# Sorted expert mixture: best two experts by maxima, bf16 flags and one-hot rows, two return queues; keys laid out ahead of queries

### What does this kernel compute?

```python
# causal self-attention of layer 1, 16 heads of 8
q, k, v = heads(x @ Wq), heads(x @ Wk), heads(x @ Wv)
scores = where(causal, -inf, einsum('bhqd,bhkd->bhqk', q, k) * rel_emb[clip(|i-j|, 0, 16)])
ctx = softmax(scores / sqrt(8)) @ v
# ... linear cross-attention ...
# mixture of layer 1: 1024 tokens, 8 experts, best 2 of each token
conf = sigmoid(x @ conf_w.T + conf_b) * wealth
top, idx = top_k(conf, 2)                 # of equals, the lower index
share = softmax(top)
y_e = down_e @ (silu(gate_e @ x) * (up_e @ x))     # inner width 512
x = x + sum over the two of share * y_idx
```

### Which lines change?

The mixture's best two experts are found by a maximum, a test for equality and a tie-break by a falling row (`down`), twice, in place of all comparisons. The flags, the triangle `earlier`, the row `count`, the one-hot matrices and what they are multiplied with are bf16. The row number is multiplied as two parts (chunk less tile, lane less lane) and the share as three bf16 parts, and their sums are added afterwards. POOL makes one of the two parts and copies `earlier` and `count` to bf16. The twenty matmuls of ones ahead of the tiles go, and others are put ahead of the flags (3, 3 and 14), ahead of the row product (14) and ahead of the share product (8). The first expert weights are copied ahead of the shares, and ACT runs one Silu early. ACT's queue carries half of the return from `routed` and half of the output. In the attention, keys are projected, split and stacked ahead of queries, ACT makes the key heads 2 and 3 of batch element 0 in POOL's place, and the ones ahead of the scores are 8 for 20. Declarations, and the constants, are left out here.

```diff
@@ -53,7 +53,7 @@
 ACT_STEPS = ["a_q"]
-ROUTE_DVE = ["f_z", "f_sel", "f_bs", "f_mine", "f_own", "f_rows", "f_part", "f_share"]
+ROUTE_DVE = ["f_z", "f_sel", "f_bs", "f_where", "f_mine", "f_rows", "f_own", "f_part", "f_share"]
 ROUTE_PE = ["f_tot", "f_pos", "f_row", "f_parts"]
@@ -313,18 +325,19 @@
-                        sp.wait_ge(p_high[b], 2)
+                        sp.wait_ge(p_high[b], 1)
+                        if b:
+                            sp.wait_ge(p_pair, 2)
+                            sp.wait_ge(p_head, QH * (j + 1) - 2)
+                        stack(kreps[:, j], 0, khigh, d_k)
+                        stack(kreps[:, j], 2, khigh, d_k)
+                        sp.wait_ge(p_low[b], 1)
+                        stack(kreps[:, j], 1, klow, d_k)
+                        sp.wait_ge(p_high[b], 3)
                         stack(reps[:, b, j], 0, qhigh, d_q)
                         stack(reps[:, b, j], 1, qhigh, d_q)
-                        sp.wait_ge(p_high[b], 3)
-                        if b:
-                            sp.wait_ge(p_head, QH * (j + 1))
-                        stack(kreps[:, j], 0, khigh, d_k)
-                        stack(kreps[:, j], 2, khigh, d_k)
-                        sp.wait_ge(p_low[b], 2)
+                        sp.wait_ge(p_low[b], 3)
                         stack(reps[:, b, j], 2, qlow, d_q)
-                        sp.wait_ge(p_low[b], 3)
-                        stack(kreps[:, j], 1, klow, d_k)
             if stages > 5:
@@ -333,12 +346,9 @@
                 for b in both:
-                    for k in range(2):
-                        at = (k * B + b) * T
-                        sp.dma_start(back[:, b, k], routed[at:at + T].rearrange("(c p) d -> p c d", p=P)).then_inc(d_back[b], 16)
-            for b in both:
-                sp.wait_ge(x_ready[b], stages)
-                sp.dma_start(out[b].rearrange("(c p) d -> p c d", p=P), x[:, b]).then_inc(d_out, 16)
+                    fetch_back(sp, b, 0)
+            sp.wait_ge(x_ready[0], stages)
+            sp.dma_start(out[0].rearrange("(c p) d -> p c d", p=P), x[:, 0]).then_inc(d_out, 16)
             sp.wait_ge(d_out, 16 * B)
@@ -422,6 +432,8 @@
                             pool.wait_ge(d_k[b][i // QH], 16 * 3)
+                        if b == 0 and i // 2 == 1:
+                            continue
                         if b and i % 2 == 0:
@@ -440,8 +452,13 @@
                     pool.wait_ge(xn_ready[b], 6 * NC)
+                pool.tensor_copy(earlier[:, :], C["earlier"])
+                pool.tensor_copy(count[:, :], C["count"]).then_inc(v_ones, 1)
                 pool.dma_start(tokens.rearrange("(q p) d -> p q d", p=P), xn[:, :, :, :].rearrange("p b c d -> p (b c) d")).then_inc(d_tok, 16)
                 pool.wait_ge(d_tok, 16)
+                pool.wait_ge(f_where, after("f_where"))
+                pool.tensor_tensor(mine[:, :, 1], where[:, :, :], off_lane[:, :].unsqueeze(2).broadcast_to([P, 2 * NQ, TILES]),
+                                   ALU.mult).then_inc(f_lanes, 1)
                 pool.wait_ge(f_rows, after("f_rows"))
@@ -516,10 +533,14 @@
                     act.wait_ge(p_ps[b], 1)
+                    act.activation(khigh[:, b], ps[:, NC * b + 2], ACT.Copy).then_inc(p_high[b], 1)
+                    act.wait_ge(p_ps[b], 2)
                     act.activation(qhigh[:, b, QS], ps[:, NC * b + 1], ACT.Copy, scale=float(HD) ** -0.5).then_inc(p_high[b], 1)
                     act.activation(qhigh[:, b, QA], ps[:, NC * b + 1], ACT.Copy, scale=scale[:, 0:1]).then_inc(p_high[b], 1)
-                    act.wait_ge(p_ps[b], 2)
-                    act.activation(khigh[:, b], ps[:, NC * b + 2], ACT.Copy).then_inc(p_high[b], 1)
+                act.wait_ge(d_k[0][0], 16 * 3)
+                for i in (2, 3):
+                    act.activation(khead[:, i], kreps[:, 0].bitcast(F32), ACT.Copy, scale=C["rowhead"][0:KR, i:i + 1])\
+                        .then_inc(p_pair, 1)
@@ -562,6 +583,7 @@
                 act.activation(other[:, :], second[:, :], ACT.Exp).then_inc(f_eb, 1)
+                act.activation(warmed[:, :], second[:, :], ACT.Silu)
@@ -577,6 +599,12 @@
                     act.activation(sg[:, k % 2], ps[:, 2 * (k % 2)], ACT.Silu).then_inc(t_s, 1)
+                for i in range(YB):
+                    act.wait_ge(d_y[i], 16 * ((TILES - 1 - i) // YB + 1))
+                for b in both:
+                    fetch_back(act, b, 1)
+                act.wait_ge(x_ready[1], stages)
+                act.dma_start(out[1].rearrange("(c p) d -> p c d", p=P), x[:, 1]).then_inc(d_out, 16)
@@ -914,18 +942,19 @@
                 link(dve.tensor_tensor(lg_, lg_, each(R["fw"]), ALU.mult))
-                compare(lg_)
-                equal(lg_)
-                lower_equal()
-                rank_of()
-                chosen().then_inc(f_sel, 1)
-                for k in range(2):
-                    last = dve.tensor_scalar(ranked[:, k], rank_, float(k), None, ALU.is_equal)
-                link(last)
-                link(dve.tensor_tensor(slotted[:, 1], lg_, ranked[:, 1], ALU.mult))
-                dve.tensor_reduce(top, lg_, AX.X, ALU.max)
-                link(dve.tensor_reduce(second[:, :], slotted[:, 1], AX.X, ALU.add))
+                def best(v, at, largest):
+                    link(dve.tensor_reduce(largest, v, AX.X, ALU.max))
+                    link(dve.tensor_tensor(ranked[:, at], v, spreadout(largest), ALU.is_equal))
+                    link(dve.tensor_tensor(slotted[:, at], ranked[:, at], each(C["down"]), ALU.mult))
+                    link(dve.tensor_reduce(part[:, :], slotted[:, at], AX.X, ALU.max))
+                    link(dve.tensor_tensor(ranked[:, at], slotted[:, at], spreadout(part[:, :]), ALU.is_equal))
+                best(lg_, 0, top)
+                link(dve.scalar_tensor_tensor(exps_, ranked[:, 0], BIG, lg_, ALU.mult, ALU.add))
+                best(exps_, 1, second[:, :])
+                dve.tensor_tensor(picked[:, :, :], ranked[:, 0], ranked[:, 1], ALU.add).then_inc(f_sel, 1)
                 dve.tensor_tensor(second[:, :], second[:, :], top, ALU.subtract).then_inc(f_bs, 1)
@@ -940,33 +969,31 @@
                                        lg_.unsqueeze(1).broadcast_to([P, 2, NQ, E]), ALU.mult))
-                link(dve.tensor_reduce(sorted_[:, :], slotted_, AX.X, ALU.add))
-                dve.tensor_tensor(value[:, :], C["owner"], sorted_[:, :], ALU.subtract)
-                link(dve.tensor_copy(sorted_i[:, :], sorted_[:, :]))
+                link(dve.tensor_reduce(left[:, :], slotted_, AX.X, ALU.add))
+                link(dve.tensor_copy(sorted_i[:, :], left[:, :]))
+                dve.tensor_scalar(tile_i[:, :], sorted_i[:, :], 7, None, ALU.arith_shift_right)
                 link(dve.tensor_scalar(inside_i[:, :], sorted_i[:, :], P - 1, None, ALU.bitwise_and))
+                dve.tensor_copy(tile_of[:, :], tile_i[:, :])
                 link(dve.tensor_copy(inside[:, :], inside_i[:, :]))
-                link(dve.tensor_tensor(sorted_[:, :], sorted_[:, :], inside[:, :], ALU.subtract))
-                link(dve.tensor_tensor(where[:, :, :], over_tiles(sorted_[:, :]), over_tokens(C["tiles"]), ALU.is_equal))
-                dve.tensor_tensor(mine[:, 0], where[:, :, :], over_tiles(value[:, :]), ALU.mult).then_inc(f_mine, 1)
+                dve.tensor_tensor(off_tile[:, :], C["chunk"], tile_of[:, :], ALU.subtract)
+                dve.tensor_scalar(off_lane[:, :], inside[:, :], C["lane"], None, ALU.subtract)
+                dve.tensor_tensor(where[:, :, :], over_tiles(tile_of[:, :]), over_tokens(C["tiles"]), ALU.is_equal).then_inc(f_where, 1)
+                dve.wait_ge(f_where, after("f_where"))
+                dve.tensor_tensor(mine[:, :, 0], where[:, :, :], over_tiles(off_tile[:, :]), ALU.mult).then_inc(f_mine, 1)
+                dve.wait_ge(v_ones, 3)
                 for i in range(2 * NQ):
-                    dve.tensor_scalar(place[:, i], C["count"], inside[:, i:i + 1], None, ALU.is_equal).then_inc(f_put, 1)
-                link(dve.scalar_tensor_tensor(begun[:, :, :], first[0:1, 1:E].unsqueeze(1).broadcast_to([1, TILES, E - 1]), float(P),
-                                              C["tiles"][0:1].unsqueeze(2).broadcast_to([1, TILES, E - 1]), ALU.mult, ALU.is_le))
+                    dve.tensor_scalar(place[:, i], count[:, :], inside[:, i:i + 1], None, ALU.is_equal).then_inc(f_put, 1)
+                dve.wait_ge(f_row, after("f_row"))
+                link(dve.tensor_tensor(row_f[:, :], C["spare"], ps[:, 6, TILES:2 * TILES], ALU.subtract))
+                link(dve.scalar_tensor_tensor(to_row[:, :], ps[:, 6, 0:TILES], float(P), row_f[:, :], ALU.mult, ALU.add))
+                dve.tensor_scalar(from_row[:, :], to_row[:, :], NQ * P - 1, None, ALU.bitwise_and).then_inc(f_rows, 1)
+                link(dve.tensor_tensor(begun[:, :, :], first[0:1, 1:E].unsqueeze(1).broadcast_to([1, TILES, E - 1]),
```

(110 more changed lines are left out.)

### What did one profiled run look like?

How to read it: one execution, slowest core, us unless ns; L and a number is a source line. 1 busy time by engine, 2 the same in 40 slices (tenths; PEclk the granted TensorE clock), 3 DMA queues, 4 the chain that set the end, 5 groups by cost and what they waited for, 6 DMA issues and landing times. The chain is left out here.

```text
span 405.6 us, 8365 instructions
## 1 busy us (share of the span) xinstructions
PE 358.1 (88%) x3124; PEld 288.2 (71%) x3124; DVE 272.8 (67%) x597; ACT 183.0 (45%) x473; POOL 152.0 (37%) x168
## 2 busy tenths in 40 slices
PE   7999799898999989999999999787468999999960
PEld 4595477666888557778887788544468789999950
DVE  4866799867455568888899888677545045565532
ACT  2541467713820238998898889411000043323210
POOL 5205999942000249734400000042101237767630
PEclk9999899987899999999999999999555699999995
DMA  7300000000000065620000000294100001111105
GB/s 224 139 2 0 2 2 2 2 0 2 1 2 0 2 142 131 143 55 2 2 2 2 2 2 2 64 366 194 53 1 0 26 15 47 52 44 51 45 30 155
DMA packets 11927, 20.34 MB, mean 50 GB/s; under 512 B 2192, under 2 KB 6800, under 8 KB 11760
## 3 DMA queue, kind: packets, MB, share of 16 engines
q1 hardware_dynamic: 10128, 15.86, 13.0%
q0 software_dynamic: 1616, 3.54, 2.8%
q10 hardware_dynamic: 144, 0.41, 0.4%
HBM read 12.53 MB, written 2.56 MB: 37 GB/s over the span
## 5 line engine op out<-in xcount | busy, mean ns | idle before, releaser
L533 ACT ACTIVATE probT<-ps,snm 128x512 f32<-128x512 f32 (+3 forms) x128 | 66.4, 530 | 14.2 <-DVE snm L835 14.1
L358 POOL TENSOR_SCALAR vare<-mv 128x4 f32<-128x4 f32 x12 | 2.8, 230 | 137.8 <-DVE mv L598 137.8
L1257 PE MATMUL ps<-khead,reps 96*128 96x368 f32 (+4 forms) x224 | 50.8, 326 | 3.5 <-POOL khead L427 1.0
L835 DVE TENSOR_REDUCE snm<-ps 128x2 f32<-128x512 f32 (+2 forms) x64 | 51.2, 821 | 1.7
L1257 PEld LDWEIGHTS ps<-khead,reps 96*128 96x128 f32 x224 | 38.0, 195 | 12.3 <-ACT probT L533 6.1
L1385 PE MATMUL ps<-xgT,wt 128*128 128x128 f32 x368 | 44.9, 275 | 0.3 <-ACT xgT L570 0.3
L1278 PE MATMUL ps<-cst,probT 128*128 128x128 f32 x320 | 44.2, 276 | 1.0 <-DVE probT L845 0.4
L427 POOL TENSOR_TENSOR khead<-kreps,cst 96x512 fp32r<-96x512 f32 x32 | 32.3, 1039 | 30.5 <-PE ps L1257 21.5
L1385 PEld LDWEIGHTS ps<-xgT,wt 128*128 128x128 f32 x368 | 42.9, 192 | 0.5 <-ACT xgT L570 0.5
L450 POOL DMA_INDIRECT xg<-tokens,from_row x23 | 25.1, 1091 | 40.4 <-DVE from_row L962 26.1
L470 ACT ACTIVATE xnT<-ps 128x512 f32<-128x512 f32 x12 | 7.1, 597 | 69.6 <-PE ps L1023 69.6
(11 more groups left out here) (227 smaller groups left out, 724.2 us busy)
## 6 DMA issues: line engine op xcount, KB each, us to landing
wall<-in_fgu SPq DMA_DIRECT2D x8, 512.0 KB, 8.1
reps<-qhigh SPq DMA_DIRECT2D x16, 128.0 KB, 2.3
wall<-in_fdn SPq DMA_DIRECT2D x8, 256.0 KB, 8.4
w<-in_w SPq DMA_DIRECT2D x1, 1024.0 KB, 9.4
kreps<-xnTh SPq DMA_DIRECT2D x16, 64.0 KB, 2.0
reps<-qlow SPq DMA_DIRECT2D x8, 128.0 KB, 2.4
back<-routed SPq DMA_DIRECT2D x4, 256.0 KB, 3.7
cst<-in_cst SPq DMA_DIRECT2D x1, 541.0 KB, 6.9
```

Source lines behind the costliest of these rows:

```text
L533: last = act.activation(sprob[:, par, j, at:at + w], ps[:, 2 * par + j, at:at + w], ACT.Exp, bias=snm[:, par, m + j:m + j + 1], accum_out= ...
L835: last = dve.tensor_reduce(snm[:, par, m:m + 2], two[:, :, at:at + w], AX.X, ALU.max, negate=True)
L1257: return pe.matmul(dst[:, to:to + k1 - k0], reps[:, b, pair // 2, v, c * P:(c + 1) * P], khead[:, i_, k0:k1], **flags)
```

### How fast was the old version?

| | before |
|---|---|
| median of three runs | 408.43 us |
| the profiled execution | 407.75 us |
| its span in the profile | 405.6 us |
| PE busy | 358.1 us (88%) |
| DVE busy | 272.8 us (67%) |
| ACT busy | 183.0 us (45%) |
| POOL busy | 152.0 us (37%) |
| causal attention, first and last score matmul begin | 149.5 us, 253.3 us |
| router matmuls end, first layer of the first tile begins | 288.3 us, 325.95 us |
| last tile of the mixture ends on PE | 390.64 us |

### What happened to the run time?

The kernel now needs 3.8% less time.

The changed kernel took 393.6 us, the median of four runs (390.8 to 394.85), against 408.33 us for the kernel before, also of four runs (407.9 to 409.92). The ratio is 0.9623 with a 95% interval of 0.9561 to 0.9685.

A forecast was written before the change was run, and what follows sets the result against it. The prediction took the chain of waits between router and first tile, with PE at 1.2 GHz, as the main bound. Gains of 15 us there, 2 us at the attention and 1 us from queues sum to 18: 390.5 us, between 385 and 398.

The forecast's parts named there:

- this stretch: Between router and first tile, where PE and DVE alternate on the chain of waits: 15 us net gain.
- the price of a pass: Router to first tile: 0.218 us per pass at 1.2 GHz; 48 bf16 passes take 10.5 us, half at full clock.
- the work of DVE between the products: Splitting shares into three parts and copying weights ahead of them puts about 3 us before the last product.
- The maxima: Choice of experts: more small DVE operations replace five wide ones, saving about half a microsecond.
- ones can hold the clock: Ones before the router's narrow matmuls, where the clock was still 0.98, may well hold it; no separate size given.
- The new ones: Between router and first tile they can hold PE back: none at full clock, up to about 5 us at 1.2 GHz.
- The 23 tiles should run as before: The 23 tiles behind the stretch from router to first tile: no change in time.
- The attention's head start: First scores: low keys land about 2 us earlier and ACT takes over one pair of heads; 2 us gain.
- The two queues: End of kernel: the 4.41 us return and the output split over two queues give about 1 us.
- The way to the slower side: Gaps after the row product leave about ten tiles at half speed; kernel ends near 415 us; chance of slower 0.03.

### Why the prediction came out right on the time, and which steps missed

The main cause of the outcome is the bf16 operands between the router and the first tile. With them alone undone the changed kernel took 403.67 us instead of 393.6. In the profile the stretch from the last layer norm to the first tile falls from 42.4 to 24.6 us. The kernels with single edits compare so:

| kernel | last layer norm to first tile |
|---|---|
| before | 42.4 us |
| before, without the twenty ones | 36.7 us |
| before, with the ones moved as in the change | 36.0 us |
| changed, operands back in fp32 | 36.6 us |
| changed, without its new ones | 25.1 us |
| changed | 24.6 us |

So 5.7 us come from the twenty matmuls of ones that stood ahead of the first tile, and 12.0 us from bf16, measured with the split parts kept, so that the cost of splitting is not in it. The 0.1 us that is left over comes from everything else together (maxima in place of comparisons, new ones, split shares, reordered copies), where gains and costs cancel. This rest is the difference between two kernels that differ in several things at once, so what each of these is worth isn't shown by a run.

bf16 is not the only way to part of this gain. With the ones alone moved, and the operands fp32 as before, the kernel took 399.6 us for 407.84 by the medians, and 395.8 us in its two fastest executions. The missing twenty ones are worth 5 us of that, so the moved ones gave some 3 to 7.5 us more there. In its profiled execution, which took 403.6 us, the clock was lost as the fp32 passes began, hence the 36.0 us of the table. In the changed kernel the same ones gave nothing that the times show.

Point by point:

- The forecast was 390.5 us, between 385 and 398; measured were 393.6. It put 15 us on this stretch, 2 us on the attention, 1 us on the end, and had the tiles run as before.
- That the stretch sets the end, and that fewer passes and the missing twenty ones shorten it, was right. The stretch gave 17.8 us for 15. Two of its terms were mis-sized, in opposite directions. One is the price of a pass: it was taken as 0.218 us at 1.2 GHz, or half of that at full clock, 10.5 or 5.2 us for 48 passes. Measured were 0.55 us for totals and positions, 2.56 for the row product and 0.73 for the share product, 3.84 us in all, and of these the 2.56 wait for DVE. The same products took 21.0 us before, so they saved 17.2 us where the forecast's prices give 10.5 or 15.8. The other is the work of DVE between the products: the forecast put 3 us more before the last one and nothing more before the row product. Measured were 4.6 us more before the last (6.2 us for 1.6) and 1.3 us more before the row product (4.7 us for 3.4). That 15 us came as near as it did is partly luck, as these two misses cancel in part. The maxima saved half a microsecond, as forecast: from the router to the flags' first pass it is 4.9 us for 5.5. A bf16 pass took about 0.045 us. The Trainium skill, in "TensorE: Matmul & The Clock Gate", section "Weight-path perf modes — Fast Weight Load (FWL) and DoubleRow", says that a faster weight load is used for 128 weights whose type isn't FP32 and measures about twice the speed. The trace agrees: at full clock a weight load took 192 ns in the router, whose operands are fp32, and 96 ns in the totals. In the chain of waits the sixteen fp32 passes of the router, as narrow as the totals' 8 columns, took 1.70 us at full clock, 0.106 us each, and the eight bf16 passes of the totals 0.34 us, 0.043 us each. That is somewhat more than twice.
- The forecast reasoned that ones can hold the clock, and that this matters for the gain. The first half is right: the router's sixteen passes took 1.70 us in place of 3.23 in the chain of waits, at a clock of 1.00. The second isn't: without the new ones the kernel took 391.43 us. Once the passes are bf16, the clock has little left to act on: at 0.50 totals and positions took 0.63 us and the share product 1.1, at 1.00 they took 0.55 and 0.7 us. And the router's quicker passes gained nothing in the end, as the ones ahead of them made them begin later: from the last layer norm to the totals it was 8.8 us with the ones and 8.9 without. What remained, 0.5 us on the stretch, doesn't show in the time.
- The new ones were said to hold PE back by nothing at full clock and by up to 5 us at 1.2 GHz. They held it back by nothing: the row product began 5.3 us after the totals in the changed kernel and in the one without them.
- "The 23 tiles should run as before" missed by 3.4 us. The first tile's first layer took 3.17 us for 2.05, since the clock was 0.50 when it began, and later waits for gathers grew from 0.6 to 1.8 us and one for copied weights added 0.7 us. The half-speed first tile came back when the twenty ones alone were taken out of the kernel before (2.99 us), so the ones had bought about 1 us with their 5.7.
- The attention's head start was there: POOL began on the low keys 6.5 us after the layer norm for 8.9, where 2 us were forecast, and the first scores began 8.7 us after it for 11.1. In the profile none of it reached the end. The first two groups of scores now come back to back, the third has to wait for the exponentials of the first, and PE stands idle for 1.98 us. The clock then falls to 0.50 for some 7 us, and eight transposes that took 1.05 us take 1.92. With twenty ones ahead of the scores instead of eight the clock fell too. The prediction's step, that an earlier low key is 2 us of time, left out this second wait. By the times of the attention's part alone (0.9934 of the kernel before) it isn't all lost, so how much it is worth stays open between 1 and 4 us.
- The two queues gave 0.6 us for 1: from the first issue of the return to the last block's landing 5.3 us for 5.9.
- The way to the slower side, about ten tiles at half speed, did not come: only the first tile was slow.

### What carries over to other kernels?

Where narrow matmuls stand in a chain with short vector work, count the passes and look at the operands' type before the clock: exact bf16 parts cut both the number of passes and the price of each, and a product that took 7 us took 0.7. Count the splitting too: with the copies that were moved ahead it put 6 us more of vector work between the products. Matmuls of ones in such waits keep the clock up but need to be shown to pay; here they gave some 3 to 7.5 us while the passes were fp32 and nothing that the times show once they were bf16, and twenty of them just ahead of the tiles cost 5.7 us to buy 1. Starting a pipeline's first stage earlier gains only as far as the second stage is ready, and an idle engine behind the head start can cost its clock.

### What did the runs show of the hardware?

- The narrowest bf16 passes hardly depend on TensorE's clock, wider ones do: eight passes of 8 columns took 0.34 us in the changed kernel at a granted clock of 1.00 and 0.35 us at 0.50 in the kernel without the new ones, sixteen of 69 columns 0.72 and 1.11 us. fp32 passes nearly double: 16 of 8 columns took 1.70 us at 1.00 and 3.23 us at 0.50, 0.106 and 0.202 us each. Their width hardly counts: 32 of 69 columns took 7.10 us at 0.50, 0.22 us each, and 32 of 23 columns 7.02 us.
- The sixteen one-hot rows of 128x128 took DVE 3.22 us in fp32 in the kernel before, 3.76 us in fp32 and 3.23 us in bf16 in the changed kernel. A single row took 281, 274 and 242 ns, so the narrower type gave little. The first of the sixteen took 277 ns before but 825 and 794 ns in the changed kernel, where POOL's multiplication for the same product ran at that moment. No run here shows whether POOL is the reason; those 0.5 us lie on the chain of waits.
- The clock can fall after an idle gap, not in it: with the attention's part alone PE stood idle until 152.19 us, the clock was 1.00 in the two microseconds up to 152 us and 0.50 from 154 to 158 us, while PE was busy without a break.
